# FF2's first quarter in the last three chunks waits for seven FF1 tiles instead of eight

## The diff under test

FF2's wait for `c_h` moves into the loop over the quarters, in front of quarters 0 and 1. Quarter 1 waits for all eight tiles. Quarter 0 waits for seven where `late` is 1 (chunks 13, 14 and 15) and for eight elsewhere. Quarter 0 reads tiles 0 to 3 and writes `bank_`, whose last FF1 tile is tile 6. In the thirteen other chunks the second wait asks again for the value already waited for. Nothing else differs.

```diff
                     last.then_inc(c_f1, 1)
                     yield
-                pe.wait_ge(c_h, (o + 1) * FM)
                 for q in range(4):
+                    if q < 2:
+                        pe.wait_ge(c_h, (o + 1) * FM - late * (1 - q))
                     whole()
                     i = q // 2
                     for m in range((q % 2) * FM // 2, (q % 2 + 1) * FM // 2):
```

## What the kernel has to compute

```python
def geglu_ff(x, Wff1, bff1, Wff2, bff2):
    h = x @ Wff1 + bff1
    lin, gelu = jnp.split(h, 2, axis=-1)
    h = lin * (gelu * jax.nn.sigmoid(1.702 * gelu))
    return h @ Wff2 + bff2

x = attention(ln32(x, ln1_s, ln1_b), ln32(x, ln1_s, ln1_b), Wq1, Wkv1, Wo1, bo1) + x
x = attention(ln32(x, ln2_s, ln2_b), context, Wq2, Wkv2, Wo2, bo2) + x
x = geglu_ff(ln32(x, ln3_s, ln3_b), Wff1, bff1, Wff2, bff2) + x
# ... then _L1_xattn_ref(x, ctx, ctx, ...)
```

## Where the time went without the edit

| what | value |
|---|---|
| time, median of 3 runs | 1566.99 us (1565.71 to 1567.35) |
| the profiled execution: its own time / its span | 1567.26 us / 1565.5 us |
| TensorE (PE) busy | 1503.1 us, 96% |
| VectorE (DVE) busy | 1108.4 us, 71% |
| ScalarE (ACT) busy | 947.1 us, 61% |
| chain that ended last | PE 81%, DVE 10%, DMA 3%, ACT 3%, issue 2% |
| L1724 (FF2) on PE | 480 matmul records, 117.6 us, 2.9 us idle before them <- DVE hT L1359 |

### One profiled run, no edit

The page is one execution under the profiler, slowest core; times in us unless marked ns, Lnnn a source line. Parts: engine busy times, 40 slices in busy tenths (PEclk is TensorE's granted clock), DMA queues, the critical chain, the costliest instruction groups (busy, mean ns, idle before and its releaser), DMA issues.

```text
span 1565.5 us, 44474 instructions
## 1 busy us (share of the span) xinstructions
PE 1503.1 (96%) x18122; PEld 1014.7 (65%) x18122; DVE 1108.4 (71%) x2269; ACT 947.1 (61%) x1928; POOL 254.2 (16%) x347
## 2 busy tenths in 40 slices
PE   6899999999999999999999999999999999997887
PEld 5555545676767667576766767666666667574666
DVE  4477787868687686868778596877778686843443
ACT  4366777657666575666756575665757565764243
POOL 2210322121212112121202112111001010101110
PEclk9899999999999999999999999999999999999899
DMA  8823453465341432627242252445232151413210
GB/s 233 189 73 112 135 110 87 112 121 111 91 96 41 107 78 71 135 75 141 55 111 63 86 117 64 101 92 112 68 73 78 54 104 50 101 47 84 53 35 14
DMA packets 228865, 143.93 MB, mean 92 GB/s; under 512 B 92787, under 2 KB 220597, under 8 KB 228405
## 3 DMA queue, kind: packets, MB, share of 16 engines
q1 hardware_dynamic: 228597, 141.07, 38.3%
q10 hardware_dynamic: 64, 0.02, 0.0%
HBM read 92.68 MB, written 47.74 MB: 90 GB/s over the span
## 4 chain that ended last, share of the span: by engine, by line
PE 81%; DVE 10%; DMA 3%; ACT 3%; issue 2%; SPq 1%; POOL 0%; DVEq 0%; POOLq 0%; ACTq 0%
PE ps_o L1805 13%; PE ps_last L1714 11%; PE ps_last L1724 7%; PE ps_max L1438 7%; PE ps_s L1438 6%; PE ps_max L1441 6%; PE ps_s L1441 5%; PE ps_pre L1551 4%; DVE mxh L1398 4%; PE ps_pre L1560 4%; PE ps_cross L1652 2%; PE ps_cross L1656 2%; PE ps_last L1560 2%; PE ps_last L1755 2%; DVE mx L1324 1%
## 5 line engine op out<-in xcount | busy, mean ns | idle before, releaser
L1398 DVE TENSOR_REDUCE mxh<-ps_max 128x1 f32<-128x512 f32 x1024 | 657.4, 683 | 109.7 <-PE ps_max L1441 71.9
L1181 ACT ACTIVATE probs<-ps_s 128x512 f32<-128x512 f32 x1024 | 573.0, 598 | 216.8 <-PE ps_s L1441 107.1
L1805 PE MATMUL ps_o<-probs,vg 128*17 128x256 f32 x4096 | 296.0, 382 | 0.2 <-ACT o_sb L1187 0.2
L1438 PE MATMUL ps_max<-kst,qst 96*32 96x512 bf16 x2156 | 198.2, 383 | 3.2 <-DVE mxh L1398 0.7
L1438 PE MATMUL ps_s<-qst,kst 98*32 98x256 bf16 x4448 | 198.1, 273 | 1.9 <-issue 1.6
L1438 PEld LDWEIGHTS ps_s<-qst,kst 98*32 98x32 bf16 x4448 | 116.4, 96 | 78.9 <-ACT probs L1181 14.8
L1441 PE MATMUL ps_max<-kst,qst 96*128 96x512 bf16 x485 | 159.5, 382 | 8.2 <-DVE mxh L1398 4.4
L1356 DVE SCALAR_TENSOR_TENSOR th<-th,gb 128x256 f32<-128x256 f32 x128 | 59.4, 464 | 151.3 <-ACT gb L1156 150.9
L1441 PE MATMUL ps_s<-qst,kst 98*128 98x256 bf16 x936 | 158.3, 273 | 1.1 <-ACT probs L1181 0.4
L1805 PEld LDWEIGHTS ps_o<-probs,vg 128*17 128x17 f32 x4096 | 99.5, 97 | 79.3 <-issue 32.5
L1714 PE MATMUL ps_last<-y_hi,wff_hi 128*128 128x256 f32 x448 | 139.7, 312 | 5.5 <-DVE hT L1359 3.6
(11 more groups left out here) (278 smaller groups left out, 2113.2 us busy)
## 6 DMA issues: line engine op xcount, KB each, us to landing
vg<-v_s SPq DMA_DIRECT2D x64, 272.0 KB, 3.6
parts_s<-qk_parts SPq DMA_DIRECT2D x28, 384.0 KB, 4.3
o_s<-o_sb SPq DMA_DIRECT2D x64, 128.0 KB, 2.1
o_s<-o_sb SPq DMA_DIRECT2D x32, 256.0 KB, 2.8
oT<-o_s SPq DMA_DIRECT2D x62, 128.0 KB
den<-o_s SPq DMA_DIRECT2D x62, 128.0 KB
q_s<-qk_parts SPq DMA_DIRECT2D x16, 384.0 KB, 2.6
q2st<-q_s SPq DMA_DIRECT2D x16, 384.0 KB, 5.4
```

What stands on the lines that cost most here:

```text
L1181: nc.scalar.activation(probs[:, step % PR, 2 * pair:2 * pair + 2, :].rearrange("p j q -> p (j q)"), ps_s[pair][:, :], ACT.Exp, scale=SCALE ...
L1398: nc.vector.tensor_reduce(mxh[:, i % PAIRS, i // PAIRS:i // PAIRS + 1], ps_max[i % 2][:, :], AX_X, ALU.max).then_inc(g_mx, 1)
L1438: last = mm(bank[j * W:(j + 1) * W, cols_], keys[:, j * W:(j + 1) * W], queries, start=True, stop=True, tile_position=(0, j * W))
L1805: last = mm(ps_o[j * W:j * W + VW, 0:CH], vg[:, unit % VSLOTS, kt, j * VW:(j + 1) * VW], probs[:, step % PR, j, :], start=(kt == 0), stop= ...
```

## Forecast, written ahead of the run

Behind the last self-attention step a single chain through TensorE was taken as the bound. Gains of 1.6 + 1.8 + 2.9 + 0.9 = 7.2 us, taken as 6.2 for possible losses, gave 1560.8 us (1557.8 to 1564.6).

## On the chip

About level: a run takes 0.31% less time than it did.

The changed kernel took 1563.12 us (median of 11 runs, 1556.42 to 1566.61), the kernel before 1565.89 us (median of 11 runs, 1563.91 to 1568.04). The ratio is 0.9969 with a 95% interval of 0.9955 to 0.9983, that is 4.9 us less (2.7 to 7.0); the medians alone differ by 2.8 us. The single runs of the changed kernel lie up to 10 us apart, those of the kernel before 4 us here and 14 us in a later set of 34.

What follows compares the result with a forecast made beforehand.

Steps and rivals of the forecast that it cites:

- The waits: FF2 in chunks 13 to 15: quarter 0 starts when tile 6 is written, quarter 1 hardly waits; 4.2 us won.
- The clock: Behind the long pauses in chunks 13 and 14: shorter pauses may keep the clock up, giving back 1.8 and 1.7 us.
- Chunk 13: FF2 starts at 1467.05 instead of 1468.73 us, about 1.6 us won, plus 1.8 us if the clock stays up.
- Chunk 14: FF2 starts about 1.65 us earlier; with the clock 2.9 of 3.4 us, as the projection needs oT at 1517.31 us.
- Chunk 15: TensorE has other work until 0.94 us before FF2, so at most 0.94 us is won.
- the sum of 7.2 us: Last three chunks with the clock: 1.6 + 1.8 + 2.9 + 0.9 us.
- The repeated waits: Thirteen repeated waits: they add to the slower case only if TensorE's queue is empty there; no size given.
- 1 us off its sum of 7.2: A part may be lost to the clock falling at another point or a transfer as limit; 6.2 us taken.
- The slower side: Denser start makes the clock fall elsewhere, four times for 1.9 us, against 4.2 us won: 1570.4 us; slower's chance 0.03.

## Looking back

### Why the prediction was right, and where its terms were off

The forecast was 1560.8 us (1557.8 to 1564.6), faster by over 0.2%. Measured were 1563.12 us and a ratio of 0.9969 (0.9955 to 0.9983), with 1565.89 us for the kernel before. That is 0.31% faster, with an interval from 0.17 to 0.45%, so that the gain is over 0.2% is the estimate and not certain.

**The main cause.** The kernel is faster because FF2 in the last three chunks no longer leaves TensorE idle for FF1's last tile (5.1 us of pauses became 0.9), and because without the two long pauses TensorE's clock stays at its upper level. Between chunk 13's first FF1 tile and the end the changed kernel took 105.5 us in the trace, the kernel before 112.9. Without the repeated waits in the other chunks it took 105.3 us. Timed, the whole change gives 4.9 us (2.7 to 7.0).

**The waits.** The forecast said that FF2 would start when tile 6 is written, and that the second quarter would find tile 7 ready. It does: the pauses of 1.98, 2.23 and 0.94 us became 0.37 us, 0.55 us and none, and the first two quarters of chunk 13 run through in 3.72 us.

**The clock.** The forecast took the slow quarters behind the two long pauses (5.41 us for two, 3.51 us for one) for an effect of the pauses and counted 1.8 and 1.7 us for them, if the shorter pauses kept the clock up. Matmuls without use in the pauses, with FF2 still waiting for all eight tiles, brought the same quarters to 3.72 and 1.99 us at a granted clock of 1.00 and shortened the end by 2.0 + 1.7 = 3.7 us. Timed, that kernel was 3.1 us faster (0.9 to 5.2). So about half of the 7.4 us is clock, and the rest, by subtraction, earlier starts. Beside this: the Trainium skill, "TensorE: Matmul & The Clock Gate", section "HAM oscillation — how this bites in real kernels", prices low clock at its time multiplied by (1 - 1.2/2.4). The two low stretches that went were 3.4 us each, so an estimate by that page of the Trainium skill is 3.4 us for both; the trace agrees, with 1.7 us right behind each pause, and its other 0.3 us came further on (next paragraph). The same page of the Trainium skill, section "What's actually happening", has two levels, 1.2 and 2.4 GHz; the 0.50 and 1.00 of the windows agree.

**Term by term.** Chunk 13: 3.4 us forecast, 3.7 in every trace with the early start there. FF2 starts 1.6 us earlier and its first two quarters are 5.41 - 3.72 = 1.7 us shorter, as forecast. The other 0.4 us, a term that the forecast lacks, is in the second half of this FF2: it runs into the later low stretch of the clock, which both kernels have, and took 5.55 us instead of 5.95, because less of it fell into that stretch. With the pause filled it took 5.66 us, which makes that kernel's 1.7 us into 2.0. Chunk 14: 2.9 us forecast, 2.5 in the changed kernel, 2.3 with chunk 14's wait alone changed, and 2.7 without the repeated waits. The step that was off is that oT, the operand of the projection that TensorE runs behind chunk 14's first quarter, would be ready as early as before relative to the tiles. In the changed kernel VectorE's multiplication for oT waits 0.31 us for the transfer `den<-o_s`, and the projection starts 3.1 us behind tile 6's write (1516.25 to 1519.37) where the forecast had 2.8. With chunk 14 alone that wait was 0.56 us; without the repeated waits there was none, and the projection started 2.9 us behind the write. Chunk 15: 0.94 us forecast, 1.2 measured. The idle time of 0.94 us is gone as forecast; FF2's first matmul now also starts 0.16 us before the record ahead of it ends (1544.13 against 1544.29 us), and the block from there is 0.1 us shorter. That the sum of 7.2 us came so near the traces' 7.4 is in part luck: chunks 13 and 15 gave 0.3 us more each, chunk 14 0.4 us less.

**The repeated waits.** Asking thirteen times again for a value already waited for was expected to cost something only if TensorE's queue was empty. Put alone into the kernel before, these waits changed the time by 0.2 us (ratio 0.9999, 0.9985 to 1.0013): no cost that can be measured.

**Trace against timing.** The traces give 7.4 us for the whole change and 7.6 without the repeated waits. The timed ratios give 4.9 us (2.7 to 7.0) and 4.2 us (2.0 to 6.6). The forecast had taken 1 us off its sum of 7.2, for a low stretch elsewhere or a transfer as the new limit; its 6.2 us lie within both intervals, above both estimates. A part of the scatter is seen. The trace of the changed kernel reached chunk 13 5.4 us later than that of the kernel before (1457.9 to 1452.5 us). With chunk 15's wait alone changed it was 6.2 us later, though nothing ahead of it differs from the kernel before. In both, a wait of 2.6 to 2.7 us for a transfer at about 380 us, 0.6 us in the kernel before, is one piece of it.

The clock is likely another piece. Ahead of the changed part its low stretches come and go from trace to trace. Between 214 and 222 us, where all eight kernels still run the same instructions (the first FF2 starts at 335 us in the kernel before), four of the eight traces have one (the kernel before, the changed one, and those with the early start in chunk 14 alone and in chunk 15 alone) and four have none. The window in the kernel before and in the changed kernel without the repeated waits (columns: length, PE, PEld, DVE, ACT, POOL busy, PEclk, DMA, GB/s):

```profile
214.00:222.00 8.00, 6.43 (x84) 3.48 (x77) 5.01 (x9) 3.36 (x6) 0.00 (x0) 0.79 0.42 104
```

```profile
214.00:222.00 8.00, 6.12 (x104) 3.51 (x100) 6.15 (x11) 4.36 (x9) 0.00 (x0) 1.00 0.46 96
```

In the timed runs the mean granted clock lies between 0.983 and 0.990 in 34 runs of the kernel before and between 0.984 and 0.990 in the 11 of the changed one. By an estimate from the span (0.001 x 1565 us / 0.5) each 0.001 is 3.1 us of low clock, so single runs differ by more low clock than the 6.8 us of the two stretches that went. None of this has a known reason to favour one kernel. Why both intervals end below 7.4 us stays open: in all eight traces a low stretch followed the long pauses and only them in FF2's first quarters, but whether that holds in every timed run is not shown.

**The slower side.** The way named for a slower kernel was that the clock would fall elsewhere under full work. In the trace it didn't: between chunk 13's first tile and TensorE's last matmul the changed trace has one low stretch, of 6.8 us, which the kernel before has too, and the two of 3.4 us are gone.

### What to carry to other kernels

Price a pause of TensorE by the matmuls behind it as well as by its own length: here two pauses of about 2 us cost 1.7 to 2.0 us each again, since the records behind them ran at half clock. When a consumer reads only early tiles, let it wait for just what its bank and its operands need, and look next for what limits the step behind it (here the wait for a transfer, 0.3 us in one trace, 0.6 us in another and nothing in a third). Where single runs scatter by more than the effect, cut the traces at the same instruction and compare the part that was changed, but say what the timed runs give too (here 7.4 against 4.9 us). Thirteen waits that were already fulfilled were no cause worth chasing.

### What the runs showed of the hardware that was not expected

Pauses of 1.98 to 2.48 us in front of FF2 were followed by a granted clock of 0.50 in every trace that had them, four times in chunk 13 and four times in chunk 14: in the kernel before, with the repeated waits alone, with the early start in chunk 15 alone, and in that one of chunks 13 and 14 that was left as it was when the other alone started early. When the pause was 0.25 to 0.56 us, whether by an earlier start or by matmuls without use, the low stretch was gone in all of them. Before chunk 15's FF2, where TensorE stood idle for only 0.94 us, no low stretch came. And the same instructions did not always meet the same clock: at about 217 us, ahead of the first instruction that any of the edits touches, a low stretch stands in four of the eight traces (3.4 us long in the kernel before) and is missing from the other four.
